# The first norm, turn, rounding and half of the first projections of the second attention moved into the last batch of the first attention

### What does this kernel compute?

```python
x = layernorm(x + attn(x))                     # first attention, 16 heads of 32, causal
x = layernorm(x + xattn(x, ctx))               # second attention, 8 groups
x = layernorm(x + moe(x))

def bitlinear(x, w):                           # used by attn
    s = 127.0 / clip(max(abs(x), -1), 1e-05)
    xq = clip(round(x * s), -128, 127) / s     # w is rounded to -1, 0, 1
    return einsum('bnc,oc->bno', xq, wq)

def xattn(h, cond):
    ln_out = ln(h, ln_w, ln_b)
    def lin(w, w_scale, in_scale):             # in_scale per channel
        y = clip(ln_out / in_scale, -448, 448).bfloat16
        return einsum('bsi,oi->bso', fp8_roundtrip(y) * in_scale, w) * w_scale
    q, qx, k = (ln(lin(...)) for each of wq, wqx, wk)    # ln over a head's 128 columns
    v = lin(wv, wv_scale, v_in_scale)
    kx, vx = split(cond @ w_kv_x.T);  kx = ln(kx)
    cat = concat(gqa(q, k, v), gqa(qx, kx, vx))
    return fp8_roundtrip(clip(cat / proj_smooth)) @ wproj.T * scales
```

### Which lines change?

The two norms of batch 0's tokens go into the first quad of batch 3, one step after each of its four `best`. The four turns and the four roundings go into the last quad of batch 3: three of the roundings' 24 steps after each of five `best`, the other nine ahead of the reciprocals of the sums. TensorE projects token tiles 0 and 1 of the first group once the attention's output is scaled, while VectorE finds its scales and rounds it; their statistics stand ahead of the output tiles on VectorE. The weights `wb` of the first group are loaded as soon as the cut weights are stored and their place is free, the conditions and `wkx` once the attention's output is rounded. Two buffers change places (`zln`, `x_odd`), the turned output goes to other banks, and the pair of tiles 0 and 1 now stands before the context in the order of the first group's norms. The helpers moved are unchanged but for what is shown.

```diff
@@ -118,7 +118,7 @@
 
     (wqkv, wpa, raw_wb, cut_wb, xin, x_first) = carve(
         0, ([K, 3 * D], BF16), ([K, D], BF16), ([2, G, GW], F16), ([2, G, GW], F16), ([2, J, D], F32), ([J, D], F32))
-    (wb, wproj, xq, x_odd, zln, lnT, yq, eq) = carve(
+    (wb, wproj, xq, zln, x_odd, lnT, yq, eq) = carve(
         0, ([2, 2, K, GW], F16), ([2, NY * D], F16), ([2, 4, K, S], F16), ([J, D], F32), ([J, D], F32),
         ([2, S], F32), ([4 * S], BF16), ([4 * S], BF16))
     rw = sb("rw", [P, K, E], F32)
...
@@ -321,6 +321,10 @@
     def norms(f):
         return f * NP + contexts(f)
 
+    def order(f):
+
+        return ORDER if f else (0, CTX, 1)
+
     def half(f):
         return slice(f // G % 2 * SC, (f // G % 2 + 1) * SC)
 
@@ -371,14 +375,20 @@
                 sp.wait_ge(s["lo_ok"], (b + 1) * 4)
                 for n in range(2):
                     sp.dma_start(wbd[:, :, n, b, :].rearrange("g p c -> p g c"), cut_wb[:, n]).then_inc(s["cut_out"], 16)
+                if b == B - 1:
+                    sp.wait_ge(s["cut_out"], K * 2 * 16)
+                    sp.wait_ge(s["vA_ps"], B * J)
+                    sp.wait_ge(s["qk_ps"], B * QUADS)
+                    sp.dma_start(wb[:, 0], wbd[0]).then_inc(s["wb_in0"], 16)
+                    sp.wait_ge(s["aT_ps"], B * J)
+                    sp.wait_ge(s["xa_ok"], B * J)
+                    conditions(0)
+                    sp.dma_start(wkx, a["wkvxT"][0]).then_inc(s["wkx_in"], 16)
                 sp.wait_ge(s["prA_ok"], (b + 1) * J)
                 sp.dma_start(x1d[b], x_first).then_inc(s["x1_out"], 16)
                 if b == 0:
                     sp.wait_ge(s["x1_out"], 16)
                     tokens(0)
-            sp.wait_ge(s["cut_out"], K * 2 * 16)
-            conditions(0)
-            weights(0)
             for it in range(NG):
                 b, g = divmod(it, G)
                 if it + 1 < NG:
@@ -443,17 +453,16 @@
                 inv_sqrt(rstd[:], rin[:], J, (s["var_r"], b + 1), s["rstd_r"])
 
             def unit_norm(f, n):
-                slot = ORDER[n]
+                slot = order(f)[n]
                 if slot == CTX and not shared(f):
                     return
                 w = 1 if slot == CTX else 2 * NU
                 inv_sqrt(rB[:, slot, 0:w], tB[:, slot, 0:w], w, (s["var_u"], norms(f) + n + shared(f)), s["rstd_u"])
 
-            pool.wait_ge(s["prA_ok"], B * J)
+            token_norm(0)
+            token_norm(1)
             pool.wait_ge(s["cut_out"], K * 2 * 16)
             output_weights(0)
-            token_norm(0)
-            token_norm(1)
             for n in range(NP + 1):
                 unit_norm(0, n)
             for f in range(1, NG):
@@ -530,6 +539,14 @@
                 highs(b, 3)
                 value(b, 2)
                 value(b, 3)
+
+            def token_turned(b, k, at):
+                act.wait_ge(s["zT_ps"], b * K + k + 1)
+                if k == 0:
+                    act.wait_ge(s["x1_out"], (B - 1 if b == 0 else B) * 16)
+                act.wait_ge(s["yq_ok"], b * K + k - 1 if k > 1 else b * K)
+                nc.scalar.activation(lnT[:, k % 2, :], bank[at][:], ACT.Identity, scale=lnwb[:, 0, k:k + 1],
+                                     bias=lnwb[:, 1, k:k + 1]).then_inc(s["zT_ok"], 1)
 
             reciprocals(0, 5)
             turned(0, s["xiT_ps"], xiT, s["xiT_ok"], range(J), 4)
@@ -555,20 +572,17 @@
                                 turned(b + 1, s["xiT_ps"], xiT, s["xiT_ok"], range(2 * n - 2, 2 * n), 4)
                             if n == 5:
                                 highs(b + 1, 0)
+                        if not nxt and g == QUADS - 1 and n in (0, 1, 3, 5):
+                            k = (0, 1, 3, 5).index(n)
+                            token_turned(0, k, 4 + k % 2)
                 quad_out(b, QUADS - 1)
                 copy(sums, bank[7][:], s["sums_ok"])
                 if nxt:
                     highs(b + 1, 1)
                     rest_of_front(b + 1)
-                turned(b, s["xaT_ps"], xaT, s["xaT_ok"], range(J), 0)
+                turned(b, s["xaT_ps"], xaT, s["xaT_ok"], range(J), 0 if nxt else 4)
                 if nxt:
                     maxima(b + 1, 0)
-
-            def token_turned(b, k, at):
...
             def row_turned(b, k, at):
                 act.wait_ge(s["rT_ps"], b * K + k + 1)
@@ -651,8 +665,6 @@
                         unit(it + 1, n)
                     opening(it + 1)
 
-            for k in range(K):
-                token_turned(0, k, 3 + k % 2)
             for j in range(J):
                 normed(0, j)
             for n in range(NU + 1):
@@ -813,6 +825,39 @@
                               start=(k == 0), stop=(k == K - 1))
                 last.then_inc(s["prA_ps"], 1)
 
+            def turn_tokens(b, k, at):
+
+                pe.wait_ge(s["zln_ok"], b + 1)
+                for j in range(J):
+                    last = nc.tensor.transpose(bank[at][:, j * P:(j + 1) * P], zln[:, j, k * P:(k + 1) * P], ident[:])
+                last.then_inc(s["zT_ps"], 1)
+
+            def project(f, j, what):
...
             reciprocals(0, 5)
             pe.wait_ge(s["R_ok"], 1)
             turn(0, xi, s["xi_ok"], s["xiT_ps"], s["xiT_ok"], range(J), 4)
@@ -839,6 +884,10 @@
                             turn(b + 1, xi, s["xi_ok"], s["xiT_ps"], s["xiT_ok"], (0, 1), 4)
                         if front and n == 2:
                             turn(b + 1, xi, s["xi_ok"], s["xiT_ps"], s["xiT_ok"], (2, 3), 4)
+                        if not nxt and g == QUADS - 1 and n in (0, 1, 3):
+                            if n == 3:
+                                pe.wait_ge(s["zT_ok"], 1)
+                            turn_tokens(0, (0, 1, 3).index(n), (4, 5, 5, 4)[n])
                     score_tiles(b, (g, 4), None)
                     if front:
                         pe.wait_ge(s["xiT_ok"], (b + 2) * J)
@@ -850,6 +899,9 @@
                         score_tiles(b, None, (g + 2, 0))
                     score_tiles(b, (g, 5), (g + 2, 1) if g + 2 < QUADS else None)
                     attend_quad(b, g, 1)
+                    if not nxt and g == QUADS - 1:
+                        pe.wait_ge(s["zT_ok"], 2)
+                        turn_tokens(0, 3, 5)
                     if front:
                         project_quad(b + 1, 1)
                     attend_quad(b, g, 2)
@@ -864,7 +916,13 @@
                     last.then_inc(s["aT_ps"], 1)
                 if nxt:
                     rest_of_front(b + 1)
-                turn(b, xa, s["xa_ok"], s["xaT_ps"], s["xaT_ok"], range(J), 0)
+                else:
+                    pe.wait_ge(s["ad_ok"], B * J)
+                    for what in ("q", "kv"):
+                        project(0, 0, what)
+                        project(0, 1, what)
+                    pe.wait_ge(s["zT_ok"], K)
+                turn(b, xa, s["xa_ok"], s["xaT_ps"], s["xaT_ok"], range(J), 0 if nxt else 4)
                 if nxt:
                     score_tiles(b + 1, None, (0, 0))
                 output_tile(b, 0)
@@ -877,13 +935,6 @@
                     for n in range(2, NT):
                         score_tiles(b + 1, None, (0, n))
 
-            def turn_tokens(b, k, at):
...
             def turn_rows(b, k, at):
                 for j in range(J):
                     last = nc.tensor.transpose(bank[at][:, j * P:(j + 1) * P], xs[b % 3][:, j, k * P:(k + 1) * P], ident[:])
@@ -905,32 +956,6 @@
                 for k in range(K):
                     last = mm(bank[7][:, 0:2 * GD], cond[:, k, :], wkx[:, k, :], start=(k == 0), stop=(k == K - 1))
                 last.then_inc(s["kvx_ps"], 1)
-
-            def project(f, j, what):
...
             def unit(f, n):
 
@@ -1085,16 +1110,11 @@
                                   start=(n == 0), stop=(n == NY - 1))
                     last.then_inc(s["pr_ps"], 1)
 
-            for k in range(K):
-                if k >= 2:
-                    pe.wait_ge(s["zT_ok"], k - 1)
-                turn_tokens(0, k, 3 + k % 2)
+            pe.wait_ge(s["prA_ok"], B * J)
             context(0)
-            for j in (0, 2):
-                for what in ("q", "kv"):
-                    project(0, j, what)
-                    project(0, j + 1, what)
-            pe.wait_ge(s["zT_ok"], K)
+            for what in ("q", "kv"):
+                project(0, 2, what)
+                project(0, 3, what)
             for n in range(NU + 1):
                 unit(0, n)
             opening(0)
@@ -1205,6 +1225,8 @@
                 dve.wait_ge(s["yq_ok"], b * K + k)
                 if k == 0:
                     dve.wait_ge(s["kv_ps"], max(b - 1, 0) * G * NP)
+                    dve.wait_ge(s["x1_out"], (B - 1 if b == 0 else B) * 16)
+                    dve.wait_ge(s["cut_out"], K * 2 * 16)
                 for q in range(4):
                     d(v.tensor_scalar(yq[:, q * S:(q + 1) * S], lnT[:, k % 2, :], inv_in[:, q, k:k + 1], FP8_MAX,
```

(200 more changed lines are left out.)

### What does the profiler show before the change?

How to read it: one execution, slowest core, us unless ns; L and a number is a source line. 1 busy time by engine, 2 the same in 40 slices (tenths; PEclk the granted TensorE clock), 3 DMA queues, 4 the chain that set the end, 5 groups by cost and what they waited for, 6 DMA issues and landing times. The chain is left out here.

```text
span 2733.1 us, 40736 instructions
## 1 busy us (share of the span) xinstructions
PE 2065.8 (76%) x15066; PEld 1323.1 (48%) x15066; DVE 1731.3 (63%) x4843; ACT 1026.3 (38%) x2059; POOL 374.1 (14%) x362
## 2 busy tenths in 40 slices
PE   3677767773588888888888888888888888366672
PEld 1233323331466666666666666666666665222220
DVE  6555555556486887776867776877767766521124
ACT  1443435251244444444443444443444444011112
POOL 1010000100010110110110110110111100034453
PEclk9676867676799999999999999999999999578896
DMA  4011121012121121121111321111221100779997
GB/s 141 1 58 58 47 54 47 16 47 81 55 65 45 48 64 58 51 90 32 45 57 40 103 71 48 48 63 32 72 70 36 59 9 11 281 238 307 293 267 228
DMA packets 66554, 234.90 MB, mean 86 GB/s; under 512 B 10496, under 2 KB 19840, under 8 KB 55488
## 3 DMA queue, kind: packets, MB, share of 16 engines
q1 hardware_dynamic: 40464, 163.49, 16.5%
q0 software_dynamic: 13024, 41.49, 7.7%
q10 hardware_dynamic: 12880, 27.41, 3.2%
HBM read 212.04 MB, written 42.88 MB: 93 GB/s over the span
## 5 line engine op out<-in xcount | busy, mean ns | idle before, releaser
L476 ACT ACTIVATE region<-ps 128x512 f32<-128x512 f32 (+3 forms) x408 | 238.9, 602 | 522.1 <-PE ps L986 330.4
L927 PE MATMUL ps<-heavy 128*128 128x256 f16 (+1 forms) x4096 | 368.6, 247 | 44.2 <-issue 22.3
L927 PEld LDWEIGHTS ps<-heavy 128*128 128x128 f16 x4096 | 321.2, 98 | 128.5 <-issue 55.9
L955 PE MATMUL ps<-region 128*128 128x512 f32 (+1 forms) x1024 | 340.0, 459 | 27.5 <-ACT region L603 25.9
L411 POOL TENSOR_TENSOR region<-region,mhalf 128x10 f32<-128x10 f32 (+1 forms) x80 | 149.7, 1871 | 1322.8 <-DVE region L1419 1322.8
L617 ACT ACTIVATE region<-ps,region 128x512 f32<-128x512 f32 x256 | 178.2, 696 | 253.3 <-DVE region L1476 252.8
L999 PEld LDWEIGHTS ps<-region 128*128 128x128 f32 x2048 | 254.3, 194 | 38.7 <-issue 30.3
L999 PE MATMUL ps<-region 128*128 128x128 f32 x2048 | 271.3, 279 | 0.5 <-DVE region L1497 0.4
L592 ACT ACTIVATE region<-ps,region 128x128 f32<-128x128 f32 x512 | 189.6, 471 | 75.9 <-DVE region L1447 75.9
L1476 DVE TENSOR_REDUCE region<-ps 128x1 f32<-128x512 f32 x256 | 175.2, 685 | 65.2 <-PE ps L955 65.2
L710 PE MATMUL ps<-region 32*128 32x384 f16 (+3 forms) x1536 | 137.0, 384 | 103.0 <-DVE region L1306 88.9
(11 more groups left out here) (238 smaller groups left out, 3175.1 us busy)
## 6 DMA issues: line engine op xcount, KB each, us to landing
heavy<-wbd SPq DMA_DIRECT2D x32, 1536.0 KB, 6.7
heavy<-in_w1v1T SPq DMA_DIRECT2D x32, 1536.0 KB, 10.3
heavy<-in_wprojT POOLq DMA_DIRECT2D x32, 512.0 KB, 5.0
region<-in_w2a ACTq DMA_DIRECT2D x29, 512.0 KB, 5.6
wbd<-heavy SPq DMA_DIRECT2D x8, 1536.0 KB, 7.7
region<-in_wkvxT SPq DMA_DIRECT2D x16, 512.0 KB, 3.9
region<-in_w2b ACTq DMA_DIRECT2D x29, 256.0 KB, 6.8
heavy<-in_wbT POOLq DMA_DIRECT2D x4, 1536.0 KB, 11.2
```

Source lines behind the costliest of these rows:

```text
L476: nc.scalar.activation(out, in_, ACT.Copy, scale=scale).then_inc(done, 1)
L927: last = mm(out, xq[:, f // G % 2, q, k, blk], wb[:, f % 2, part, k, c:c + w], start=(n == 0), stop=(n == 7))
L955: return mm(out, uf[:, q, blk], keys, start=True, stop=True)
```

### How fast was the old version?

| | us |
|---|---|
| median of 3 runs | 2737.95 (2735.54 to 2741.18) |
| the profiled execution | 2734.92 |
| its span in the trace | 2733.1 |
| TensorE busy | 2065.8 (76%) |
| VectorE busy | 1731.3 (63%) |
| ScalarE busy | 1026.3 (38%) |

### Did it help?

The edit saved 1.5% of the run time.

| | before | after |
|---|---|---|
| median, us | 2736.74 (2730.89 to 2741.18, 4 runs) | 2691.86 (2689.64 to 2697.62, 4 runs) |
| ratio to before | 1 | 0.9846, 95% interval 0.9829 to 0.9864 |
| span of the profiled execution, us | 2733.1 | 2687.8 |
| VectorE busy, us | 1731.3 | 1729.6 |

The kernel is 44.9 us faster in the medians; the ratio stands for 42 us, its interval for 37 to 47. The work is the same, as VectorE's busy time shows; only its place has changed.

The account below looks back on a forecast made before the run. A 58.8 us stretch with one engine busy at a time was taken to set the end. 58.8 less 3 less 21 (14, 4 and 3) is 35; 2737.95 less 35 is 2703 us, between 2690 and 2716.

Parts of the forecast that it names:

- 58.8 us of serial work go, save 3 for the context's product: Between first attention's last output tile and second half of first projections: 58.8 us vanish, except 3 for context's product and handovers.
- The norms cost 4 us in the first quad: In batch 3's first quad, where VectorE's row maxima release TensorE, the moved norms delay by 4 us.
- The roundings cost 14 us of 25.8, as part of them falls into idle time: In batch 3's last quad, VectorE's idle time takes up much of the 25.8 us of roundings; 14 us of delay remain.
- 3 us for turns, statistics and scales near the output tiles: Near batch 3's output tiles, turns, statistics and scales delay by 3 us.
- The projections of tiles 0 and 1 run while VectorE rounds the output: At the first attention's end, projections of tiles 0 and 1 run during VectorE's output rounding; no delay was counted for them.
- The strongest way to the other side: TensorE's clock stays 0.76 for the second attention's first 200 us, costing some 57 us: 2760 us; slower given 0.03.
- The 5.1 us of waiting for the store of the last tokens: Behind the last output tile, the 5.11 us wait goes for nothing in return, batch 0's stored tokens being long there.

### Why was the prediction right, and where its terms missed?

The prediction said 2703 us, faster, with a range of 2690 to 2716; measured were 2691.86, 44.9 us below before in place of 35. Its mechanism held: the main cause is that a stretch in which one engine at a time worked, between the last output tile and the second half of the first projections, was taken away, and its work put beside the last batch of the first attention. The stretch went from 58.8 us to 1.9, and the batch grew by 17.0. Taken in steps, the first row maximum of the second attention came 10.2 us earlier with the norms alone moved, 28.8 with the turns and roundings too, and 42.8 with all. Every term of the sum missed the same way, by 8.0 us together, so the mechanism was right but the gain was forecast too small, and the measured time lies only 1.9 us inside the range.

- *58.8 us of serial work go, save 3 for the context's product.* Right; 1.9 us were left (666.29 to 668.18), so the 3 us were 1.1 too many.
- *The norms cost 4 us in the first quad.* Right: with the norms alone moved, the reciprocals of batch 3 came 3.7 us later, though VectorE's steps take about 10, and the kernel took 2723.77 us against 2734.36.
- *The roundings cost 14 us of 25.8, as part of them falls into idle time.* Right: moving turns and roundings too brought the reciprocals another 13.3 us back, to 162.13 us behind the reciprocals of batch 2. The idle time that took up the rest stands in these rows of before, behind the first join of the last quad; it adds up to 11.4 us, which leaves 14.4 of 25.8:

```profile
612.14 1.23 DVE L1325 SCALAR_TENSOR_TENSOR region<-region 128x1024 f32<-128x1024 f32 x1 [0.69 <-ACT region L511]
614.12 0.96 DVE L1325 SCALAR_TENSOR_TENSOR region<-region 128x768 f32<-128x768 f32 x1 [0.75 <-ACT region L511]
615.62 0.96 DVE L1325 SCALAR_TENSOR_TENSOR region<-region 128x768 f32<-128x768 f32 x1 [0.54 <-ACT region L511]
621.70 0.96 DVE L1325 SCALAR_TENSOR_TENSOR region<-region 128x768 f32<-128x768 f32 x1 [5.12 <-ACT region L511]
623.45 0.96 DVE L1325 SCALAR_TENSOR_TENSOR region<-region 128x768 f32<-128x768 f32 x1 [0.80 <-ACT region L511]
627.94 0.56 DVE L1373 RECIPROCAL region<-ps 128x64 f32<-128x64 f32 x1 [3.52 <-PE ps L859]
```

  That the place between the joins is what saves was shown by putting all roundings behind the joins: the reciprocals came 8.2 us later and the kernel took 2698.04 us, 6.2 more than after.
- *3 us for turns, statistics and scales near the output tiles.* This is a term that was mis-sized: statistics and scales measured 0.0. From the reciprocals to the end of the last output tile are 19.79 us after and 19.76 before. (The turns stand ahead of the reciprocals, so what they cost is inside the 13.3 us.) VectorE's statistics took the place of its wait of 3.25 us for the first output tile, in this row of before:

```profile
643.47 0.75 DVE L1333 SCALAR_TENSOR_TENSOR heavy<-ps,sa,heavy 128x512 f32<-128x512 f32 x1 [3.25 <-PE ps L812]
```

- *The projections of tiles 0 and 1 run while VectorE rounds the output.* Right: with them and their statistics put back behind the output tiles, the first maximum came 13.9 us later, and the last output tile did not move (181.89 against 181.92 us behind the reciprocals of batch 2).
- *What follows starts earlier and is otherwise the same.* This step was not said, but the sum rests on it, and it missed 2.9 us. From the start of the second half of the projections to the first group's first maximum are 26.1 us before and 23.3 after. The difference is TensorE's own: the 64 products took 5.44 us in place of 7.02, and the score products of the first group 4.71 in place of 5.38, while the wait between them stayed (6.91 us before, 6.89 after). The granted clock over the stretch was 0.63 before (706 to 733) and 0.77 after:

```profile
668.00:691.00 23.00, 14.47 (x105) 12.09 (x103) 6.87 (x36) 6.95 (x14) 2.52 (x2) 0.77 0.61 237
```

  Over the 64 products alone it was 0.77 before and 1.00 after. That the clock can do this was shown by keeping TensorE busy with other products during the gap of the kernel before: the first 64 products then took 5.44 us in place of 6.90, and the stretch from the projections' start to the first maximum fell from 39.6 to 36.2 us. The Trainium skill, "TensorE: Matmul & The Clock Gate", Part 1, says that the array gets half or all of its pulses by how busy the engine has been; the traces agree, with 0.60 where TensorE was busy 6.90 us of 20 (680 to 700 before) and 1.00 where the added products kept it busy for 29.00 of 29. The clock lagged behind the load here: from 720 to 740 before, TensorE was busy 16.40 us of 20 at only 0.57, behind 20 us in which it had been busy 7.02.

With these, 58.8 less 1.9 less 17.0 plus 2.9 is 42.8, which is what the two traces show at that point. The medians of whole executions differ by 44.9 us against four runs of before and by 42.5 against 19 others (median 2734.36 us), which scatter over 21 us; so no run here shows the change to be worth more than 42.8.

The strongest way to the other side, that the clock stays at 0.76 for 200 us, did not come: it was 0.64 from 680 to 700, but 1.00 from 700 to 720 and 0.99 from 800 to 1000. Moving the work into the last batch closed a gap of TensorE rather than opening one: its longest idle time between the last batch and the first group's first maximum was 22.32 us before and 6.89 after.

The 5.1 us of waiting for the store of the last tokens went as forecast: what the first norm needs had been stored three batches earlier. The wait also guards space, which the forecast did not say: the turned tokens (`lnT`) lie where `x_first` lies, out of which that store reads (`carve`). So with the norms alone moved the wait still stood in the gap, ahead of ScalarE's copy into `lnT`; it is gone after because the roundings end before batch 3 writes `x_first`. The Trainium skill, "DMA: Bandwidth & Descriptors", Rules for kernel authors, says to issue a transfer early and to wait on its semaphore late. The trace agrees: the first group's weights, issued at 613.72 us, held up nothing when the projections began at 649.63, which waited for VectorE. That the earlier loads gain nothing by themselves is argued and not run: before, the first projections started at 693.09, right behind the last rounding (692.98), with the weights issued at 650.43.

### What carries over to other kernels?

Where one stage ends and the next begins, look for a stretch in which one engine works at a time, and for the last round of the stage before it, whose own look-ahead has nothing left to place. The price of filling that round is not the moved work but, about, what exceeds the idle time between the steps that others wait for: here 10 us of norms cost 3.7, 25.8 us of roundings cost 13.3, and projections on another engine cost nothing. Compare such changes at a point right behind them, counted from one right ahead of them: 42.8, 36.3, 28.8 and 10.2 us were told apart there, while whole executions of one kernel scattered over 21 us.

### What did the runs show of the hardware that was not expected?

Closing the gap also made the first work behind it faster: 64 products of 256 columns took 7.02 us at a granted clock of 0.77 before and 5.44 at 1.00 after. And 128 products of f32 with 128 columns became 256 instructions that ran 28.75 us at a granted clock of 1.00, 0.22 us for each product, so work that was meant to fill a gap of 22 us overran it.
